# A two-layer graph network: both edge networks as plain fp32 matmul pairs in the two row halves of the array

## The chip, the cores and the metric

One core of one Trainium2 chip runs the whole program. The metric is the device time of one execution in microseconds (us); the number shown is the median of three runs.

## The reference

The graph has 3125 nodes and 103125 edges. The first layer makes, for every edge, a weight matrix out of the edge's own 48 features with a small network, and multiplies the gathered node row by it. It does so twice (pass 1 with network 0, pass 2 with network 1), with a mean over the edges of each node and a normalisation behind each:

```python
def _edge_weights(edge_attr, w1, b1, w2, b2):
    h = relu(edge_attr @ w1 + b1)          # 48 -> 48
    return h @ w2 + b2                     # 48 -> 16*16 + 16*4 = 320
w = _edge_weights(edge_attr, fc0_w1, fc0_b1, fc0_w2, fc0_b2)
msg_s = einsum('ei,eij->ej', x[dst], wa);  msg_v = einsum('ei,eij,ec->ejc', x[dst], wb, sh1)
out = seg_mean(concat(msg_s, msg_v), src);  s0, v0 = normalised parts of out
w = _edge_weights(edge_attr, fc1_w1, fc1_b1, fc1_w2, fc1_b2)
msg = einsum(s0[dst], wa) + einsum(v0[dst], sh1, wb);  node1 = seg_mean(msg, src)
```

The second layer is a relational convolution: rows are gathered, weighted by edge and relation, and summed by destination, again twice (passes 3 and 4).

## The kernel before

The edges are cut into 202 groups of 512 (`GROUPS`), each of four tiles of 128 edges (`TILE_G`). Four passes run over all groups, one after the other; `n` = 0 to 3 is the pass in the code. Every engine has its own program and waits on semaphores; buffers that change with the group come in twos (`b` = g % 2) or, for gathered rows, in fours (`RING`).

Pass 1, for one group g:

- SyncE loads the transposed edge features `attr_s[b]` (L266).
- GpSimd issues four indirect DMAs (L324) that gather the node rows of the group's edges into `rows[r]`. Behind them it makes one subtraction (L336), `cut[64:113] = hid - cut[0:49]`. It does the gathers of g before the subtraction of g and the gathers of g+1 behind it.
- TensorE makes the hidden values of **both** networks with one fp32 matmul, 512 columns wide (`make_hidden`, L382): network 0 comes out in PSUM rows 0 to 48 and network 1 in rows 64 to 112 (`H1AT` = 64).
- ScalarE rectifies them twice (L586, L587): into `cut[0:49]`, rounded to fp32r, and into `hid`, all 113 rows in fp32. It then stores network 1's rows to `hid_d` for pass 2 (L592).
- TensorE makes the 320 weights of each edge (`make_weights`, L391). The stationary operand is `cut`, which holds the rounded top of the hidden values in rows 0 to 48 and the rest (what GpSimd subtracted) in rows 64 to 112. Two fp32r matmuls per tile, with `w2a_top` and `w2a_rest`, accumulate: eight for a group.
- VectorE multiplies the weights by the gathered rows (`products`, L777, twice), sums (L795), makes the vector part (L799), splits the messages into three bf16 parts (L735, L751), makes one-hot arrays by comparison (L747 `low`, four a group, 784 wide; L744 `dseg`) and stacks parts and one-hots (L761, three a group).
- ScalarE makes further one-hots by Abs and Relu and two of the casts of the parts.
- TensorE adds the messages of group g-2 into the node sums in PSUM banks 0 and 1 (`scatter`, L370, six bf16 matmuls of 392 columns per tile), and counts edges by relation in bank 2 with one matmul of 196 columns per tile (L374).

TensorE's order in a step of pass 1 (`step1`) is: weights of g, hidden values of g+2, scatter of g-2. VectorE's order is: `first_rest` of g-1, both products of g, `second_rest` of g-1 (one-hots and L751), the sums, the first stack, L799, the other two stacks. VectorE never waits for TensorE's scatter in the order of the code other than through the double buffers.

In pass 2 there is no hidden layer: SyncE loads the stored rows into `hid[b][64:113]` (L278), and `make_weights` makes one plain fp32 matmul per tile, which shows as two matmul records, out of 113 rows (rows 0 to 63 meet zero weights). Pass 2 gathers from `row_d`, passes 3 and 4 from tables `y1_d` and `y2_d`.

The start: GpSimd clears `cut`, `w1_s`, `w2a_s`, `w2b_s` and `attr_s` (L308 to L312), and SyncE waits for that before it loads the weights. VectorE splits the weights of network 0 into top and rest (L805, L806).

Of the kernel before, what the change touches and what calls it, by code (L numbers as in the profile page):

```python
# [45 lines left out]
def gnn_kernel(nc, x, dst, src, typ, attr, vec, w1, fcb, w2a, w2b, bn0, bn1, rw1, rr1, rb1, rw2, rr2, rb2,  # L46
# [5 lines left out]

    hid_d = nc.dram_tensor("hid_d", (GROUPS, HROWS, GROUP), f32, kind="Internal").ap()
    row_d = nc.dram_tensor("row_d", (NPAD, FT), f32, kind="Internal").ap()
# [4 lines left out]
    with ctx:  # L59
# [10 lines left out]
        k16, k32 = sb("k16", [P, K_END], f16), sb("k32", [P, Q_END])  # L70
        w1_s, fcb_s = sb("w1_s", [P, H1AT + HROWS]), sb("fcb_s", [H1AT + HROWS, 1])
        w2a_s, w2b_s = sb("w2a_s", [H1AT + HROWS, NW1]), sb("w2b_s", [H1AT + HROWS, NW1])
# [5 lines left out]
        rr2_s = sb("rr2_s", [P, 2, 8, NS])  # L78

        w2a_top, w2a_rest = sb("w2a_top", [H1AT + HROWS, NW1], f32r), sb("w2a_rest", [H1AT + HROWS, NW1], f32r)  # L80

# [15 lines left out]

        attr_s = [sb(f"attr{b}", [P, GROUP]) for b in range(2)]
        hid = [sb(f"hid{b}", [H1AT + HROWS, GROUP]) for b in range(2)]

        cut = [sb(f"cut{b}", [H1AT + HROWS, GROUP], f32r) for b in range(2)]
        rows = [sb(f"rows{r}", [P, TILE_G * RT]) for r in range(RING)]
# [18 lines left out]
        sq = sb("sq", [P, LO4])  # L121
        zeros = sb("zeros", [P, LO8], bf16)
        cdt = sb("cdt", [P, LO16])
# [10 lines left out]
        PS = ctx.enter_context(nc.psum_tensor("PS", [P, 8, 512], f32))  # L134
        ACC, CNT, HP, WP = 0, 2, 3, 4

# [5 lines left out]
        s_hid, s_relu, s_hst = sem("hidden_made"), sem("hidden_rectified"), sems("hidden_stored")  # L142
        s_cut, s_wcut = sem("hidden_rest_left"), sem("weights_cut")
        s_w = [sem(f"weights_made{n}") for n in range(2)]
# [12 lines left out]
        s_late, s_yact, s_rest = sem("late_loaded"), sem("odd_table_rows_made"), sem("second_pass_arrays")  # L157
        s_clear, s_dif, s_hold = sem("operands_cleared"), [sem(f"distances_made{n}") for n in range(4)], sem("scalar_may_go")

# [75 lines left out]
        def _(eng):  # L235
            eng.dma_start(vec_s, vec).then_inc(s_edge, 16)
            for t, s in ((typ_i, typ), (src_i, src), (dst_i, dst)):
                eng.dma_start(t[:, :], s).then_inc(s_edge, 16)
            eng.wait_ge(s_clear, 1)


            for t, s in ((k16, cst16), (w1_s[0:FD], w1), (fcb_s, fcb), (w2a_s[0:HROWS], w2a),
                         (w2a_s[H1AT:H1AT + HROWS], w2a), (w2b_s[H1AT:H1AT + HROWS], w2b)):
                eng.dma_start(t[:, :], s).then_inc(s_small, 16)
# [17 lines left out]
            def pass1(g, b):  # L262
                if not first(g):
                    eng.wait_ge(s_hid, g - 1)
                at = ds(g * GROUP, GROUP) if not isinstance(g, int) else slice(g * GROUP, (g + 1) * GROUP)
                eng.dma_start(attr_s[b][0:FD, :], attr[:, at]).then_inc(s_in[0][b], 16)  # L266
            groups(eng, pass1)
# [3 lines left out]
            for b in range(2):  # L271
                eng.wait_ge(s_hst[b], 16 * STEPS)

            def pass2(g, b):
                if not first(g):
                    eng.wait_ge(s_w[1], 2 * (g - 1))
                at = ds(g, 1) if not isinstance(g, int) else slice(g, g + 1)
                eng.dma_start(hid[b][H1AT:H1AT + HROWS, :], hid_d[at, :, :].rearrange("a k n -> k (a n)")).then_inc(s_in[1][b], 16)  # L278

# [26 lines left out]
        def _(eng):  # L306

            for t in (cut[0], cut[1]):  # L308
                eng.memset(t[:, :].bitcast(f32), 0.0)
            for t in (w1_s, w2a_s, w2b_s, attr_s[0], attr_s[1]):  # L310
                last = eng.memset(t[:, :], 0.0)
            last.then_inc(s_clear, 1)  # L312
            for t in (rw1_s, rw2_s):
# [46 lines left out]
        def _(eng):  # L360
            mm = nc.tensor.matmul
            eng.wait_ge(s_small, 96)

            def scatter(n, g, b, cols, lo, halves):

                eng.wait_ge(s_stk[n], g + 1)
                for u in range(TILE_G):
                    for part_ in range(3):
                        for half in range(halves):
                            last = mm(PS[0:cols, ACC + half, 0:LO8], stk[b][:, part_, u * cols:(u + 1) * cols],  # L370
                                      low[b][:, u, half * LO8:(half + 1) * LO8], start=False, stop=True,
                                      skip_group_check=True)
                    if n == 0:
                        last = mm(PS[:, CNT, 0:LO16], dseg[b][:, u, :], dlow[b][:, u, :], start=False, stop=True,  # L374
                                  skip_group_check=True)
# [8 lines left out]
            def make_weights(n, g, rows_, weights):  # L384
# [22 lines left out]
            for half in range(2):  # L407
                mm(PS[:, ACC + half, 0:LO8], zeros[:, 0:P], zeros[:, 0:LO8], start=True, stop=True, skip_group_check=True)
            mm(PS[:, CNT, 0:LO16], zeros[:, 0:P], zeros[:, 0:LO16], start=True, stop=True, skip_group_check=True)\
                .then_inc(s_scat[0], 1)  # L410
            make_hidden(0, 0)
            make_hidden(1, 1)
            eng.wait_ge(s_wcut, 1)
            pipelined(eng, step1)
# [99 lines left out]
        def _(eng):  # L514
# [5 lines left out]
            act(norm[:, :], norm[:, :], ACT.Sqrt).then_inc(s_rt, 1)  # L520
            eng.wait_ge(s_small, 96)

# [56 lines left out]
            def rectify(g, b):  # L579
                eng.wait_ge(s_hid, g + 1)  # L580
                if not first(g):
                    eng.wait_ge(s_cut, g - 1)
                    eng.wait_ge(s_hst[b], 16 * (turn(g, b) - 1))
                    eng.wait_ge(s_w[0], 2 * (g - 1))

                act(cut[b][0:HROWS, :], PS[0:HROWS, HP, :], ACT.Relu, bias=fcb_s[0:HROWS, 0:1])  # L586
                act(hid[b][:, :], PS[0:H1AT + HROWS, HP, :], ACT.Relu, bias=fcb_s[:, 0:1]).then_inc(s_relu, 1)  # L587

            def store_hidden(g, b):
                eng.wait_ge(s_relu, g + 1)  # L590
                at = ds(g, 1) if not isinstance(g, int) else slice(g, g + 1)
                eng.dma_start(hid_d[at, :, :].rearrange("a k n -> k (a n)"), hid[b][H1AT:H1AT + HROWS, :])\  # L592
                   .then_inc(s_hst[b], 16)
# [63 lines left out]
        def _(eng):  # L657
# [64 lines left out]

            eng.wait_ge(s_small, 96)
            eng.wait_ge(s_rt, 3)
# [57 lines left out]
            def pass1(g, b, r, k_):  # L782
# [63 lines left out]
            for name, value in (("sum", NODE_SUM1), ("sq", NODE_SQ1), ("var", NODE_VAR1), ("bn", NODE_BN1)):  # L846
                next(stage)
                at(name, value)
                if name == "sum":
                    link(v.tensor_scalar(cdt[:, :], PS[:, CNT, 0:LO16], 1.0, None, ALU.max))  # L850
                    link(v.reciprocal(cdt[:, :], cdt[:, :]))
# [228 lines left out]
```

## Time and profile before

| | us |
|---|---|
| median of three runs | 4637.07 (4634.69 to 4642.57) |
| the profiled execution's own time | 4637.13 |
| its span | 4635.3 |
| busy: PE / PEld | 3698.0 / 2243.3 |
| busy: DVE / ACT / POOL | 3598.2 / 3169.5 / 3498.0 |

PE is TensorE's matmuls, PEld its weight loads, DVE VectorE, ACT ScalarE, POOL GpSimd. Read a busy share with care: records of consecutive instructions overlap (a matmul's record holds its way through the array), so that an engine with records from end to end can still have a little room. The distance between the starts of two instructions is the better measure of what one costs its engine. Pass 1 lies between some 40 and 1383 us of the span, pass 2 between 1408 and some 2450, passes 3 and 4 behind it.

### The profile page before, as it was taken

The numbers are of one execution on the slowest core, as the hardware profiler recorded it, in microseconds if no ns is written. First come the engines' busy times: TensorE is split into PE (matmuls) and PEld (weight loads), VectorE is DVE, ScalarE is ACT, GpSimd is POOL, SyncE is SP. The second block draws the span as 40 slices with busy tenths as digits, with TensorE's granted clock in tenths as the row PEclk, the third lists the DMA queues.
The fourth block names the chain that finished last, engine by engine and source line by source line (L and its number), as shares of the span: only waits on it lengthen the run. The fifth ranks groups of instructions, "written<-read, shape, count | busy, mean of one in ns | idle before, by whom it ended". The sixth has DMA issues, their size and how long they took to land.

```text
span 4635.3 us, 82752 instructions
## 1 busy us (share of the span) xinstructions
PE 3698.0 (80%) x19086; PEld 2243.3 (48%) x19086; DVE 3598.2 (78%) x10206; ACT 3169.5 (68%) x8508; POOL 3498.0 (75%) x3449
## 2 busy tenths in 40 slices
PE   6999999999996888888886877777777555556655
PEld 4777777777763455455453444444444222222222
DVE  8999999999998999999995666666665455555555
ACT  6999999999986999999994444444443444444443
POOL 6888888888866777777774777777775777777776
PEclk9999999999998999999998999999999788887787
DMA  2211121122212222222221000000001000000000
GB/s 54 35 35 35 35 36 35 35 35 35 36 34 29 34 34 34 33 34 33 33 34 40 13 12 13 13 13 13 13 13 24 7 6 7 7 6 7 7 7 7
DMA packets 157840, 111.70 MB, mean 24 GB/s; under 512 B 69153, under 2 KB 127540, under 8 KB 157672
## 3 DMA queue, kind: packets, MB, share of 16 engines
q0 software_dynamic: 103424, 41.58, 9.8%
q1 hardware_dynamic: 39914, 49.03, 3.8%
q10 hardware_dynamic: 14462, 20.73, 1.5%
q14 instruction: 36, 0.29, 0.0%
q8 instruction: 4, 0.07, 0.0%
HBM read 85.36 MB, written 25.74 MB: 24 GB/s over the span
## 4 chain that ended last, share of the span: by engine, by line
POOL 42%; DVE 29%; issue 21%; DMA 4%; PE 2%; DVEq 2%; ACT 0%; POOLq 0%; SPq 0%; ACTq 0%
POOL rows L324 42%; DVE low L747 8%; DVE prod L777 6%; DVE stk L761 4%; DVE msg L795 4%; DMA rows<-row_d,ysb 3%; DVE msg L895 1%; DVE dseg L744 1%; DVE part L751 1%; DVE rest L735 1%; PE PS L370 1%; DVEq L747 1%; DVEq L744 0%; PE PS L391 0%; PE PS L479 0%
## 5 line engine op out<-in xcount | busy, mean ns | idle before, releaser
L370 PE MATMUL PS<-low,stk 128*128 128x392 bf16 (+1 forms) x12120 | 2176.6, 331 | 407.0 <-DVE stk L761 406.8
L324 POOL DMA_INDIRECT rows<-y_d,cidx_i x1616 | 1587.2, 982 | 567.9 <-issue 491.9
L370 PEld LDWEIGHTS PS<-low,stk 128*128 128x128 bf16 (+1 forms) x12120 | 1274.4, 111 | 1347.2 <-DVE stk L761 753.3
L567 ACT ACTIVATE part<-rest 128x64 bf16<-128x64 f32 (+2 forms) x808 | 222.1, 275 | 1178.9 <-DVE rest L735 1176.9
L324 POOL DMA_INDIRECT rows<-row_d,ysb x808 | 796.8, 986 | 297.0 <-issue 220.6
L324 POOL DMA_INDIRECT rows<-in_x,ysb x808 | 848.3, 1050 | 219.7 <-issue 216.0
L502 PE MATMUL PS<-low,stk 128*128 128x392 bf16 x2424 | 605.3, 417 | 432.1 <-DVE stk L761 432.1
L761 DVE TENSOR_TENSOR stk<-high,part 128x512 bf16<-128x512 bf16 (+1 forms) x2424 | 902.2, 413 | 14.5
L956 DVE TENSOR_TENSOR msg<-rows,we 128x128 f32<-128x128 f32 (+1 forms) x404 | 109.9, 272 | 907.9 <-DMA rows<-y_d,cidx_i 907.9
L502 PEld LDWEIGHTS PS<-low,stk 128*128 128x128 bf16 x2424 | 270.5, 118 | 767.0 <-DVE stk L761 529.7
L533 ACT ACTIVATE dist<-k,s_hi 128x116 bf16<-128x116 f16 (+1 forms) x1616 | 624.4, 386 | 20.3 <-DVE early L714 15.2
L777 DVE TENSOR_TENSOR prod<-PS,rows 128x640 f32<-128x640 f32 x808 | 623.4, 810 | 3.7 <-PE PS L391 3.7
L747 DVE TENSOR_SCALAR low<-k,d_lo 128x784 bf16<-128x784 f16 (+1 forms) x1616 | 526.8, 385 | 0.0
L533 ACT ACTIVATE dist<-k,d_hi 128x128 bf16<-128x128 f16 x1616 | 513.0, 388 | 0.0
L557 ACT ACTIVATE high<-dist 128x512 bf16<-128x512 bf16 (+1 forms) x808 | 494.0, 611 | 19.6 <-PE PS L370 10.3
L747 DVE TENSOR_SCALAR low<-k,s_lo 128x784 bf16<-128x784 f16 (+1 forms) x1010 | 490.2, 501 | 0.0
L391 PE MATMUL PS<-w2b_s,hid 113*128 113x320 f32 x1616 | 472.9, 435 | 13.6 <-DVE prod L777 13.6
L542 ACT ACTIVATE ldist<-k,s_lo 128x392 bf16<-128x392 f16 x606 | 367.2, 606 | 0.0
L391 PEld LDWEIGHTS PS<-w2b_s,hid 113*128 113x128 f32 x1616 | 303.8, 191 | 127.2 <-issue 16.5
L536 ACT ACTIVATE ddist<-k,d_lo 128x196 bf16<-128x196 f16 x808 | 363.4, 450 | 0.0
L895 DVE TENSOR_REDUCE msg<-prod 128x32 f32<-128x640 f32 x404 | 310.0, 807 | 0.0
L795 DVE TENSOR_REDUCE msg<-prod 128x40 f32<-128x640 f32 x404 | 309.3, 804 | 0.0
(148 smaller groups left out, 3608.2 us busy)
## 6 DMA issues: line engine op xcount, KB each, us to landing
rows<-y_d,cidx_i POOLq DMA_INDIRECT x1616, 2.3
hid_d<-hid ACTq DMA_DIRECT2D x202, 98.0 KB
hid<-hid_d SPq DMA_DIRECT2D x202, 98.0 KB
attr<-in_attr SPq DMA_DIRECT2D x202, 96.0 KB, 2.1
rows<-in_x,ysb POOLq DMA_INDIRECT x808
rows<-row_d,ysb POOLq DMA_INDIRECT x808, 2.9
y_d<-ysb SPq DMA_DIRECT2D x4, 784.0 KB
y_d<-ysb SPq DMA_DIRECT2D x8, 196.0 KB
```

The lines of the kernel that those rows point to most:

```text
L324: eng.indirect_dma_start(rows[r][:, u * (width + room) + room:(u + 1) * (width + room)], None, table, bass.IndirectOffsetOnAxis(idx[:, g * ...
L370: last = mm(PS[0:cols, ACC + half, 0:LO8], stk[b][:, part_, u * cols:(u + 1) * cols], low[b][:, u, half * LO8:(half + 1) * LO8], start=Fal ...
L391: last = mm(PS[:, WP + 2 * h + u, 0:NW1], rows_[:, (2 * h + u) * P:(2 * h + u + 1) * P], w2, start=m == 0, stop=m == len(weights) - 1)
L502: last = mm(PS[:, 2, 0:LO8], stk[b][:, part_, u * P:(u + 1) * P], low[b][:, u, 0:LO8], start=False, stop=True, skip_group_check=True)
L533: last = act(dist[:, u * cols:(u + 1) * cols], k16[:, kcol:kcol + cols], ACT.Abs, bias=hi[:, tile(g, u)], scale=-1.0)
L536: last = act(ddist[:, u, :], k16[:, K_IOTA:K_IOTA + LO16], ACT.Abs, bias=d_lo16[:, tile(g, u)], scale=-1.0)
L542: last = act(ldist[:, u, :], k16[:, K_IOTA:K_IOTA + LO8], ACT.Abs, bias=s_lo8[:, tile(g, u)], scale=-1.0)
L557: act(high[b][:, 0:TILE_G * cols], dist[:, 0:TILE_G * cols], ACT.Relu, bias=1.0, scale=-1.0)\
L747: v.tensor_scalar(low[b][:, u, 0:width], k16[:, K_IOTA:K_IOTA + width], lo[:, tile(g, u)], None, ALU.is_equal)
L761: last = v.tensor_tensor(stk[b][:, m, 0:w * a].rearrange("p (t h f) -> p t h f", h=a, f=f), high[b][:, 0:w * a].rearrange("p (t h f) -> p ...
L777: v.tensor_tensor(prod[:, h, :].rearrange("p (t j i) -> p t j i", t=2, j=nj), PS[:, WP + 2 * h:WP + 2 * h + 2, 0:NW1].rearrange("p t (j i) ...
L795: v.tensor_reduce(mv[:, 2 * h:2 * h + 2, 0:NV + NS], pv, AX, ALU.add).then_inc(s_red[0], 1)
```

## The change

- Every group's features are stored by the host as two halves: tiles 0 and 2 (even) in rows 0 to 47 and tiles 1 and 3 (odd) in rows 64 to 111, 256 columns each. `make_hidden` becomes two fp32 matmuls of 256 columns, one per row half, into two PSUM banks. The odd half's first-layer weights have the two networks exchanged, so that network 0's hidden values stand in rows 0 to 48 for the even tiles and in rows 64 to 112 for the odd ones.
- ScalarE rectifies 128 rows by 256 columns twice, into `hid_e` and `hid_o`, and stores the two pieces of network 1 with two DMAs of 64 rows instead of one of 49.
- `make_weights` makes one plain fp32 matmul of 49 rows per tile in **both** passes: the even tile in rows 0 to 48, the odd tile in rows 64 to 112, alternating. The weights `w2a_s` and `w2b_s` stand in both halves.
- The top and rest (`cut`, `w2a_top`, `w2a_rest`), the subtraction on GpSimd, the split on VectorE and the clears at the start are gone. TensorE waits for ScalarE where it waited for GpSimd.
- The bank of the counts is needed for the hidden values, so the counts move beside the sums in banks 0 and 1, 98 columns in each: two matmuls of 98 columns per tile for one of 196.

```diff
-        w2a_top, w2a_rest = sb("w2a_top", ..., f32r), sb("w2a_rest", ..., f32r)
+        attr_s = [sb(f"attr{b}", [H1AT + FD, HALF]) for b in range(2)]
+        hid_e = [sb(f"hid_e{b}", [P, HALF]) for b in range(2)]
+        hid_o = [sb(f"hid_o{b}", [P, HALF]) for b in range(2)]
+        hid = [sb(f"hid{b}", [P, HALF]) for b in range(2)]
-        ACC, CNT, HP, WP = 0, 2, 3, 4
+        ACC, HP, WP = 0, 2, 4
+        COUNTS = PS[:, ACC:ACC + 2, LO8:LO8 + LO16 // 2]
 ...
@@ sync: loads
-            eng.wait_ge(s_clear, 1)
 ...
@@ gpsimd, pass 1
                 gather(0, g, dst_i, x, NS)
-                eng.wait_ge(s_relu, g + 1)
-                b = g % 2
-                nc.gpsimd.tensor_tensor(cut[b][H1AT:H1AT + HROWS, :], hid[b][0:HROWS, :], cut[b][0:HROWS, :].bitcast(f32),
-                                        ALU.subtract).then_inc(s_cut, 1)
@@ tensor
                     if n == 0:
-                        last = mm(PS[:, CNT, 0:LO16], dseg[b][:, u, :], dlow[b][:, u, :], start=False, stop=True, ...)
+                        for half in range(2):
+                            last = mm(COUNTS[:, half, :], dseg[b][:, u, :],
+                                      dlow[b][:, u, half * (LO16 // 2):(half + 1) * (LO16 // 2)], ...)
 ...
-                mm(PS[0:H1AT + HROWS, HP, :], w1_s[:, :], attr_s[b][:, :], start=True, stop=True).then_inc(s_hid, 1)
+                for half in range(2):
+                    at = slice(half * H1AT, half * H1AT + FD)
+                    last = mm(PS[:, HP + half, 0:HALF], w1_s[at, :], attr_s[b][at, :], start=True, stop=True)
+                last.then_inc(s_hid, 1)
 ...
-                        for m, w2 in enumerate(weights):
-                            last = mm(PS[:, WP + 2 * h + u, 0:NW1], rows_[:, (2 * h + u) * P:(2 * h + u + 1) * P],
-                                      w2, start=m == 0, stop=m == len(weights) - 1)
+                        t, first_row = rows_[u]
+                        at = slice(first_row, first_row + HROWS)
+                        last = mm(PS[:, WP + 2 * h + u, 0:NW1], t[at, h * P:(h + 1) * P], w2[at, :],
+                                  start=True, stop=True)
 ...
-                eng.wait_ge(s_cut, g + 1)
-                make_weights(0, g, cut[b], [w2a_top[:, :], w2a_rest[:, :]])
+                eng.wait_ge(s_relu, g + 1)
+                make_weights(0, g, [(hid_e[b], 0), (hid_o[b], H1AT)], w2a_s)
 ...
-                make_weights(1, g, hid[b], [w2b_s[:, :]])
+                make_weights(1, g, [(hid[b], H1AT), (hid[b], 0)], w2b_s)
@@ scalar
-                act(cut[b][0:HROWS, :], PS[0:HROWS, HP, :], ACT.Relu, bias=fcb_s[0:HROWS, 0:1])
-                act(hid[b][:, :], PS[0:H1AT + HROWS, HP, :], ACT.Relu, bias=fcb_s[:, 0:1]).then_inc(s_relu, 1)
+                act(hid_e[b][:, :], PS[:, HP, 0:HALF], ACT.Relu, bias=fcb_s[:, 0:1])
+                act(hid_o[b][:, :], PS[:, HP + 1, 0:HALF], ACT.Relu, bias=fcb_s[:, 1:2]).then_inc(s_relu, 1)
 ...
-                eng.dma_start(hid_d[at, :, :]..., hid[b][H1AT:H1AT + HROWS, :]).then_inc(s_hst[b], 16)
+                eng.dma_start(hid_d[at, 0, :, :]..., hid_o[b][0:H1AT, :]).then_inc(s_hst[b], 16)
+                eng.dma_start(hid_d[at, 1, :, :]..., hid_e[b][H1AT:P, :]).then_inc(s_hst[b], 16)
@@ vector
-            step(v.tensor_copy(w2a_top[:, :], w2a_s[:, :]))
-            v.tensor_tensor(w2a_rest[:, :], w2a_s[:, :], w2a_top[:, :].bitcast(f32), ALU.subtract).then_inc(s_wcut, 1)
```

## Rows read from the trace of the kernel before

**Rows 1.** The page's part 4: shares of the span in the chain that ended last.

```profile
POOL 42%; DVE 29%; issue 21%; DMA 4%; PE 2%; DVEq 2%; ACT 0%; POOLq 0%; SPq 0%; ACTq 0%
```

**Rows 2.** Busy time by stretch: from:to, length, PE, PEld, DVE, ACT, POOL, PE clock, DMA share, GB/s.

```profile
60.00:320.00 260.00, 259.98 (x1506) 189.73 (x1505) 260.00 (x633) 248.26 (x673) 217.17 (x198) 1.00 0.21 36
...
1450.00:1700.00 250.00, 210.73 (x979) 126.03 (x978) 241.83 (x686) 235.67 (x537) 190.58 (x196) 1.00 0.24 34
...
2550.00:3500.00 950.00, 755.59 (x4369) 412.42 (x4367) 583.64 (x1818) 417.90 (x1275) 728.72 (x727) 1.00 0.07 13
3600.00:4600.00 1000.00, 589.57 (x2364) 263.47 (x2364) 522.89 (x1974) 431.64 (x1381) 759.56 (x790) 0.81 0.07 7
```

**Rows 3.** VectorE's timeline, one group of pass 1: start us, duration us, what.

```profile
802.44 0.26 DVE L735 TENSOR_TENSOR rest<-msg,part 128x116 f32<-128x116 f32 x1
...
804.09 1.29 DVE L747 TENSOR_SCALAR low<-k,s_lo 128x784 bf16<-128x784 f16 x2
805.31 0.24 DVE L744 TENSOR_SCALAR dseg<-k,d_seg 128x128 bf16<-128x128 f16 x1
...
809.02 0.26 DVE L735 TENSOR_TENSOR rest<-msg,part 128x116 f32<-128x116 f32 x1
```

**Rows 4.** VectorE's timeline, the last whole group of pass 1.

```profile
1368.44 0.27 DVE L735 TENSOR_TENSOR rest<-msg,part 128x116 f32<-128x116 f32 x1
...
1370.09 0.74 DVE L747 TENSOR_SCALAR low<-k,s_lo 128x784 bf16<-128x784 f16 x2
1370.76 0.24 DVE L744 TENSOR_SCALAR dseg<-k,d_seg 128x128 bf16<-128x128 f16 x1
...
1374.47 0.27 DVE L735 TENSOR_TENSOR rest<-msg,part 128x116 f32<-128x116 f32 x1
```

**Rows 5.** GpSimd's timeline: one group of pass 1, and the last subtraction.

```profile
803.53 1.29 POOL L336 TENSOR_TENSOR cut<-hid,cut 49x512 fp32r<-49x512 f32 x1
804.98 1.02 POOL L324 DMA_INDIRECT rows<-in_x,ysb  x1 [0.16 <-issue]
...
810.11 1.30 POOL L336 TENSOR_TENSOR cut<-hid,cut 49x512 fp32r<-49x512 f32 x1
...
1362.96 1.28 POOL L336 TENSOR_TENSOR cut<-hid,cut 49x512 fp32r<-49x512 f32 x1
```

**Rows 6.** TensorE's timeline, the same group of pass 1.

```profile
802.57 1.20 PE L370 MATMUL PS<-low,stk 128*116 128x392 bf16 x6
...
803.61 0.25 PE L374 MATMUL PS<-dlow,dseg 128*128 128x196 bf16 x1
...
803.69 1.16 PE L370 MATMUL PS<-low,stk 128*116 128x392 bf16 x6
...
806.87 0.39 PE L391 MATMUL PS<-w2a_top,cut 113*128 113x320 f32 x1
...
808.13 1.02 PE L382 MATMUL PS<-attr,w_s 128*113 128x512 f32 x2
...
809.15 0.54 PE L370 MATMUL PS<-low,stk 128*116 128x392 bf16 x2
```

**Rows 7.** TensorE's groups of pass 1 by form: busy us, mean ns of one.

```profile
L370 PE MATMUL PS<-low,stk 128*116 128x392 bf16 x4825 | 892.9, 331 | 3.4 <-DVE stk L761 3.2
...
L382 PE MATMUL PS<-attr,w_s 128*113 128x512 f32 x394 | 201.4, 591 | 0.0
```

**Rows 8.** TensorE's timeline, one group of pass 2.

```profile
2001.39 2.16 PE L370 MATMUL PS<-low,stk 128*128 128x392 bf16 x12 [0.55 <-DVE stk L761]
2003.39 2.32 PE L391 MATMUL PS<-w2b_s,hid 113*128 113x320 f32 x8
```

**Rows 9.** ScalarE's timeline, the same group of pass 1.

```profile
803.84 0.67 ACT L586 ACTIVATE cut<-PS,fcb_s 49x512 fp32r<-49x512 f32 x1
804.40 0.67 ACT L587 ACTIVATE hid<-PS,fcb_s 113x512 f32<-113x512 f32 x1
804.97 0.38 ACT L533 ACTIVATE dist<-k,s_hi 128x116 bf16<-128x116 f16 x1
```

**Rows 10.** The timeline of the start, GpSimd's first subtraction and the first product.

```profile
41.21 1.26 POOL L336 TENSOR_TENSOR cut<-hid,cut 49x512 fp32r<-49x512 f32 x1 [26.45 <-ACT hid L587]
...
44.47 0.82 DVE L777 TENSOR_TENSOR prod<-PS,rows 128x640 f32<-128x640 f32 x1 [3.50 <-PE PS L391]
```

More of the change, by code:

```diff
@@ L28 @@
 NW1 = (NS + NV) * NS
+HALF = GROUP // 2
 H1AT = 64
@@ L157, in gnn_kernel @@
         s_late, s_yact, s_rest = sem("late_loaded"), sem("odd_table_rows_made"), sem("second_pass_arrays")
-        s_clear, s_dif, s_hold = sem("operands_cleared"), [sem(f"distances_made{n}") for n in range(4)], sem("scalar_may_go")
+        s_dif, s_hold = [sem(f"distances_made{n}") for n in range(4)], sem("scalar_may_go")
         def k(col, n, rows_=P):
@@ L238, in _ @@
                 eng.dma_start(t[:, :], s).then_inc(s_edge, 16)
-            eng.wait_ge(s_clear, 1)
-            for t, s in ((k16, cst16), (w1_s[0:FD], w1), (fcb_s, fcb), (w2a_s[0:HROWS], w2a),
-                         (w2a_s[H1AT:H1AT + HROWS], w2a), (w2b_s[H1AT:H1AT + HROWS], w2b)):
+            for t, s in ((k16, cst16), (w1_s, w1), (fcb_s, fcb), (w2a_s[0:HROWS], w2a),
+                         (w2a_s[H1AT:H1AT + HROWS], w2a), (w2b_s[0:HROWS], w2b),
+                         (w2b_s[H1AT:H1AT + HROWS], w2b)):
                 eng.dma_start(t[:, :], s).then_inc(s_small, 16)
@@ L264, in pass1 @@
                     eng.wait_ge(s_hid, g - 1)
-                at = ds(g * GROUP, GROUP) if not isinstance(g, int) else slice(g * GROUP, (g + 1) * GROUP)
-                eng.dma_start(attr_s[b][0:FD, :], attr[:, at]).then_inc(s_in[0][b], 16)
+                at = ds(g, 1) if not isinstance(g, int) else slice(g, g + 1)
+                eng.dma_start(attr_s[b][:, :], attr[at, :, :].rearrange("a k n -> k (a n)")).then_inc(s_in[0][b], 16)
             groups(eng, pass1)
@@ L271, in _ @@
             for b in range(2):
-                eng.wait_ge(s_hst[b], 16 * STEPS)
+                eng.wait_ge(s_hst[b], 32 * STEPS)
             def pass2(g, b):
@@ L306, in _ @@
         def _(eng):
[L308 to L312, printed above, removed]
             for t in (rw1_s, rw2_s):
@@ L361, in _ @@
             mm = nc.tensor.matmul
-            eng.wait_ge(s_small, 96)
+            eng.wait_ge(s_small, 112)
             def scatter(n, g, b, cols, lo, halves):
@@ L373, in scatter @@
                     if n == 0:
-                        last = mm(PS[:, CNT, 0:LO16], dseg[b][:, u, :], dlow[b][:, u, :], start=False, stop=True,
-                                  skip_group_check=True)
+                        for half in range(2):
+                            last = mm(COUNTS[:, half, :], dseg[b][:, u, :],
+                                      dlow[b][:, u, half * (LO16 // 2):(half + 1) * (LO16 // 2)],
+                                      start=False, stop=True, skip_group_check=True)
                 last.then_inc(s_scat[n], 1)
@@ L381, in make_hidden, with make_weights @@
                     eng.wait_ge(s_relu, g)
-                mm(PS[0:H1AT + HROWS, HP, :], w1_s[:, :], attr_s[b][:, :], start=True, stop=True).then_inc(s_hid, 1)
-            def make_weights(n, g, rows_, weights):
+                for half in range(2):
+                    at = slice(half * H1AT, half * H1AT + FD)
+                    last = mm(PS[:, HP + half, 0:HALF], w1_s[at, :], attr_s[b][at, :], start=True, stop=True)
+                last.then_inc(s_hid, 1)
+            def make_weights(n, g, rows_, w2):
                 for h in range(2):
@@ L407, in _ @@
             for half in range(2):
-                mm(PS[:, ACC + half, 0:LO8], zeros[:, 0:P], zeros[:, 0:LO8], start=True, stop=True, skip_group_check=True)
-            mm(PS[:, CNT, 0:LO16], zeros[:, 0:P], zeros[:, 0:LO16], start=True, stop=True, skip_group_check=True)\
-                .then_inc(s_scat[0], 1)
+                last = mm(PS[:, ACC + half, 0:LO8 + LO16 // 2], zeros[:, 0:P], zeros[:, :], start=True, stop=True,
+                          skip_group_check=True)
+            last.then_inc(s_scat[0], 1)
             make_hidden(0, 0)
             make_hidden(1, 1)
-            eng.wait_ge(s_wcut, 1)
             pipelined(eng, step1)
@@ L591, in store_hidden @@
                 at = ds(g, 1) if not isinstance(g, int) else slice(g, g + 1)
-                eng.dma_start(hid_d[at, :, :].rearrange("a k n -> k (a n)"), hid[b][H1AT:H1AT + HROWS, :])\
+                eng.dma_start(hid_d[at, 0, :, :].rearrange("a k n -> k (a n)"), hid_o[b][0:H1AT, :])\
+                   .then_inc(s_hst[b], 16)
+                eng.dma_start(hid_d[at, 1, :, :].rearrange("a k n -> k (a n)"), hid_e[b][H1AT:P, :])\
                    .then_inc(s_hst[b], 16)
@@ L721, in later_arrays @@
                 eng.wait_ge(s_rest, 1)
-            eng.wait_ge(s_small, 96)
+            eng.wait_ge(s_small, 112)
             eng.wait_ge(s_rt, 3)
@@ L1040 @@
     x[:NODES] = a["x"]
-    attr = np.zeros((FD, slots), np.float32)
-    attr[:, :EDGES] = a["edge_attr_48"].T
-    w1 = np.zeros((FD, H1AT + HROWS), np.float32)
-    fcb = np.zeros((H1AT + HROWS, 1), np.float32)
-    for n, at in ((0, 0), (1, H1AT)):
-        w1[:, at:at + FD] = a[f"L0_gnn_fc{n}_w1"]
-        fcb[at:at + FD, 0] = a[f"L0_gnn_fc{n}_b1"]
-        fcb[at + FD, 0] = 1
+    flat = np.zeros((FD, slots), np.float32)
+    flat[:, :EDGES] = a["edge_attr_48"].T
+    flat = flat.reshape(FD, GROUPS, 2, 2, P)
+    attr = np.zeros((GROUPS, H1AT + FD, HALF), np.float32)
+    w1 = np.zeros((H1AT + FD, P), np.float32)
+    fcb = np.zeros((P, 2), np.float32)
+    for o in range(2):
+        attr[:, o * H1AT:o * H1AT + FD] = flat[:, :, :, o].transpose(1, 0, 2, 3).reshape(GROUPS, FD, HALF)
+        for n in range(2):
+            at = (n ^ o) * H1AT
+            w1[o * H1AT:o * H1AT + FD, at:at + FD] = a[f"L0_gnn_fc{n}_w1"]
+            fcb[at:at + FD, o] = a[f"L0_gnn_fc{n}_b1"]
+            fcb[at + FD, o] = 1
     def weights(n):
```

20 lines of the change are left out of this document (7 added, 13 removed).

## The prediction

> **What bounds the kernel now.** I began with the page's chain of waits. GpSimd's gathers and their issue hold 63% of it and VectorE 29%, TensorE 2% [rows 1]. That is a mean over four passes, so the next view is the busy time by stretch [rows 2]. In pass 1 VectorE and TensorE have records over the whole 260 us, ScalarE over 248, GpSimd over 217 with only short issue gaps between. Behind pass 1 GpSimd's gathers set the pace: TensorE falls to 84%, 80% and 59%. The change touches the work of passes 1 and 2 only, and in pass 2 only TensorE's part of it.
>
> So the question is what limits a group of pass 1. Its length stands in VectorE's timeline: from L735 at 802.44 to L735 at 809.02 is 6.58 us [rows 3], and nothing in between waits. But one piece is stretched: the first two comparisons L747 take 1.22 us from start to start of what follows (804.09 to 805.31). GpSimd's subtraction runs from 803.53 to 804.82, across them [rows 5]. The trace holds the experiment too: the last subtraction is at 1362.96 [rows 5], and the next whole group on VectorE has none. There the same two comparisons take 0.67 us (1370.09 to 1370.76) and the group takes 6.03 us (1368.44 to 1374.47) [rows 4]. The difference, 0.55 us, is what VectorE loses to the subtraction in each group.
>
> TensorE comes next. From the start of the scatter at 802.57 to the first weight matmul at 806.87 is 4.30 us; weights and hidden values take until the next scatter at 809.15, 2.28 us, 6.58 in all [rows 6]. Of these the hidden matmuls' records end at 809.15, and a record holds a tail of 331 - 163 = 168 ns behind its streaming (163 ns is the start-to-start distance in the run of six, 0.98 us for six) [rows 6, 7]. So TensorE waits some 0.16 us for the stack, and its own work is about 6.42 us. It is the second bound, 0.16 us below the first. Taking VectorE's 0.55 us away is therefore worth 0.16 us a group if TensorE's work stays as it is; whether more comes depends on TensorE's new work.
>
> **The change part by part.** I take 199 groups in the steady state (58.7 to 1368.4 us at 6.58).
>
> VectorE: 6.58 becomes 6.03 as its floor. The bound from the other side is that gathers disturb it as the subtraction did. In the group of rows 4 no gather runs any more, in that of rows 3 they do; but all that is not the two comparisons takes 6.58 - 1.22 = 5.36 us in the one and 6.03 - 0.67 = 5.36 in the other, so gathers cost it nothing that shows, and I take 6.03.
>
> GpSimd: a group is now 6.58 us (803.53 to 810.11), of which subtraction and its issue take 1.45 (to 804.98) [rows 5]. Left are 5.13 us, below VectorE's. It runs ahead until the ring of four is full. Its waits there are harmless: the rows are gathered up to four groups early.
>
> ScalarE: the two Relus take 0.56 and 0.57 us from start to start at 512 columns [rows 9]; at 256 columns each costs between half of that and all of it. It falls by 0 to 0.57 us from at most 6.28 (248.26 of 260 busy) [rows 2]; hidden by VectorE either way. The second store is issued by its sequencer; if it delayed an activation by 0.1 us there is still room. The DMA engines are 21% busy [rows 2], and a load of features is issued one group ahead of its use, so more and smaller packets are hidden.
>
> TensorE, counts: one matmul of 196 columns takes 803.61 to 803.69, 0.08 us [rows 6]. Two of 98 stream the same columns; I charge 0.02 us for each extra start, 0.08 a group. Below: 0. Above: a further whole 0.08 per tile, 0.32.
>
> TensorE, one plain fp32 matmul of 320 columns: pass 2 shows eight records in 2.32 us, so (2.32 - 0.43) / 7 = 0.27 us a record, two records a matmul, 0.54 us [rows 8]. The fp32r pair of now costs 0.31 us a tile: 806.87 to 808.13 for four tiles, 1.26 us [rows 6]. Hidden values: two records 0.43 us apart (1.02 - 0.59) [rows 6, 7], so 0.86 us of streaming; at 256 columns a record is 0.21 us.
>
> No row of this trace shows two matmuls in different row halves. The bounds:
> - Not side by side at all: weights 4 x 0.54 = 2.16, hidden 0.86, together 3.02.
> - Perfectly side by side: 1.08 + 0.43 = 1.51.
> - Between: each fp32 matmul is two records in order. If matmuls start in program order, the even tile's second record waits for its first, and only the odd tile's first record runs beside it; then the odd tile's second beside the next even tile's first. Eight weight records become five steps of 0.27 = 1.35, and the hidden ones, chained on, add two steps of 0.21: 1.77.
>
> I take 1.77, as the order of instructions is given by the code. Against today's 1.26 + 0.86 = 2.12 of the same work it saves 0.35 us. TensorE's group becomes 6.42 - 0.35 + 0.08 = 6.15. Two changes between whole-array and half-array work each group cost something; I put 0.05 us in all for it, 6.20. Their bounds are 0 and twice (one tail of 0.17 us and a weight load that can't be made ahead, 0.1), 0.5.
>
> The Trainium skill has rules on both sides. "TensorE: Matmul & The Clock Gate", Part 3, says that matmuls in distinct row groups start within a few nanoseconds of each other; no row here shows it, and by it the pair could reach the second bound. "TensorEngine Tiling (Array Packing)", Key Properties, says that changing the tiling mode, and not just the tile, drains TensorE; no row here shows that either, and it speaks against this change, which changes mode twice a group.
>
> Sum for pass 1: 6.58 - 6.20 = 0.38 us, times 199 = 76 us. TensorE becomes the bound, VectorE waits a little for weights.
>
> Start: the first product comes 3.26 us after the start of the subtraction [rows 10]; without its 1.26 us and the split of the weights about 2 us go. The clears were done long before they mattered. Pass 2: TensorE's matmuls shrink, but it waits for the stack already [rows 8] and VectorE and the gathers set the time: 0, at worst a few us up or down. The load of 128 rows is made a group ahead. Passes 3 and 4 are untouched.
>
> Total: 4637.1 - 76 - 2 = 4559, I say 4560. The profiled execution's own time, against which I sum, is the median of the runs within 0.1 us.
>
> **The rivals.**
>
> *VectorE is the bound (pairs nearly perfect).* TensorE's group is then 6.42 - 0.61 + 0.08, about 5.9, and VectorE's 6.03 decides: 0.55 x 199 + 2 = 111 us, 4526. For it: rows 4 measured the 6.03. Against it: the two records of an fp32 matmul share a row half.
>
> *The changes of mode cost what a drain costs.* TensorE must let the old work out before it loads weights for the new: two tails of 0.17 us, or 0.27 us each with an exposed load. 6.15 + 0.34 = 6.49 up to 6.15 + 0.54 = 6.69: 4617 to 4657, middle about 4637. Rows 6 show such an exposed load already where the scatter starts behind its wait, which speaks for a part of it being paid today. By the skill's rule on tiling modes this is what would happen.
>
> *No overlap: slower.* The pair runs one after the other. TensorE's group is 6.42 + (3.02 - 2.12) + 0.08 = 7.40, everything else waits for it: 0.82 x 199 = 163, less 2, 4798. It decides from the point where TensorE's group passes 6.58, that is where weights and hidden values with their mode changes take over 2.2 us where 1.77 is counted. For it: no row shows overlap, and each plain fp32 record of rows 8 streams alone.
>
> *The change does not free VectorE,* because gathers that run ahead now stretch the comparisons: the group stays at 6.4 to 6.6, about 4625.
>
> **How the numbers follow.** Forecast 35%, VectorE bound 23%, mode changes 23% (split: a third faster, a fifth within, the rest slower), no overlap 15%, not freed 4%. What this kernel's measurement can tell from no change is about 0.2%, 9 us. Faster by more: 35 + 23 + 8 + 3 = 69%. Within: 6%. Slower: 25%. The range from 4515 to 4680 leaves out the case without overlap alone. The forecast's own range is 4540 to 4585.
>
> **What would show it.** In the changed trace: VectorE's two comparisons at 0.67 us; matmuls of L391's new line whose records overlap in pairs, the eight of a group within some 1.6 us; a group between L735 and L735 of 6.2 us; VectorE waiting for weights (idle before the products) by some 0.15 us. Wrong, if the eight start 0.27 us apart, or if a gap of 0.2 us or more stands ahead of the first weight matmul and of the scatter, or if pass 2 changes its length.

## The result and the profile after

The changed kernel takes 4566.6 us (median of four runs, 4559.5 to 4567.7) where the kernel before, run beside it, takes 4636.3. The ratio is 0.984, 95% interval 0.983 to 0.986. Run again later on another occasion it was 0.985 (0.983 to 0.987). The forecast was 4560. The profiled execution has a span of 4565.8 us, 69.5 less than before.

The chain of waits and the busy time by stretch answer to [rows 1] and [rows 2]:

```profile
POOL 42%; PE 28%; issue 15%; DVE 10%; DMA 4%; DVEq 0%; ACT 0%; POOLq 0%; SPq 0%; ACTq 0%
```

```profile
60.00:320.00 260.00, 260.00 (x1842) 190.23 (x1841) 254.57 (x666) 246.54 (x708) 174.03 (x167) 1.00 0.26 45
...
1350.00:1600.00 250.00, 182.07 (x946) 90.90 (x947) 238.98 (x674) 230.49 (x524) 190.86 (x195) 0.90 0.26 40
```

TensorE has taken VectorE's place in the chain (28% against 2%, VectorE 10% against 29%). In pass 1 VectorE has a little idle time now, GpSimd much (174 of 260 us against 217). In pass 2 TensorE's matmul time falls from 210.7 to 182.1 us of 250, and the pass is no shorter: its first gather to its last takes 1041.7 us before and 1041.5 after. The gain lies ahead of it: pass 2's first gather starts at 1415.4 us before and at 1340.7 after, 74.7 us earlier. TensorE waits for VectorE's stack in a group of pass 2, before by 0.55 us [rows 8] and now by more:

```profile
2004.04 2.16 PE L359 MATMUL PS<-low,stk 128*128 128x392 bf16 x12 [1.46 <-DVE stk L756]
```

VectorE's timeline of one group of pass 1, against [rows 3] and [rows 4]:

```profile
802.32 0.26 DVE L730 TENSOR_TENSOR rest<-msg,part 128x116 f32<-128x116 f32 x1
...
802.67 1.55 DVE L772 TENSOR_TENSOR prod<-PS,rows 128x640 f32<-128x640 f32 x2
...
804.15 0.75 DVE L742 TENSOR_SCALAR low<-k,s_lo 128x784 bf16<-128x784 f16 x2
...
804.82 0.24 DVE L739 TENSOR_SCALAR dseg<-k,d_seg 128x128 bf16<-128x128 f16 x1
...
808.53 0.26 DVE L730 TENSOR_TENSOR rest<-msg,part 128x116 f32<-128x116 f32 x1
```

In the kernel before, the products of the group of [rows 3] start here:

```profile
802.63 1.54 DVE L777 TENSOR_TENSOR prod<-PS,rows 128x640 f32<-128x640 f32 x2
```

And one of GpSimd's gathers in the changed kernel:

```profile
804.50 1.01 POOL L317 DMA_INDIRECT rows<-in_x,ysb  x1 [1.10 <-DVE prod L772]
```

The group is 6.21 us long, 0.37 less than before. The two comparisons take 0.67 us (804.15 to 804.82), as in the last group of the kernel before, although the gather begins in the middle of them. The products start 0.35 us behind L730's start, where they started 0.19 behind it: VectorE waits 0.16 us for the weights of its own group.

TensorE's timeline of the same group, against [rows 6]:

```profile
801.82 0.53 PE L386 MATMUL PS<-w2a_s,hid_e 49*128 49x320 f32 x1
...
801.83 0.53 PE L386 MATMUL PS<-w2a_s,hid_o 49*128 49x320 f32 x1
...
802.19 0.43 PE L386 MATMUL PS<-w2a_s,hid_e 49*128 49x320 f32 x1
...
803.00 0.60 PE L375 MATMUL PS<-attr,w_s 48*128 48x256 f32 x4
...
803.53 1.20 PE L359 MATMUL PS<-low,stk 128*116 128x392 bf16 x6
...
804.57 0.25 PE L364 MATMUL PS<-dlow,dseg 128*128 128x98 bf16 x2
...
804.66 1.17 PE L359 MATMUL PS<-low,stk 128*116 128x392 bf16 x6
...
805.66 0.25 PE L364 MATMUL PS<-dlow,dseg 128*128 128x98 bf16 x2
...
807.85 0.25 PE L364 MATMUL PS<-dlow,dseg 128*128 128x98 bf16 x2
...
808.03 0.53 PE L386 MATMUL PS<-w2a_s,hid_e 49*128 49x320 f32 x1
```

In the kernel before, the last counts ahead of the weights stand here:

```profile
806.85 0.25 PE L374 MATMUL PS<-dlow,dseg 128*128 128x196 bf16 x1
```

An even and an odd record start 0.01 us apart, and the next pair starts 0.37 and then 0.27 us later: the pairs run wholly side by side. The eight weight records take 1.18 us (801.82 to 803.00), the hidden ones 0.53 (to 803.53). From the start of the last counts to the first weight matmul it is 0.18 us (807.85 to 808.03), where it was 0.02 before (806.85 to 806.87). From this scatter to the next one (803.53 to 809.74) it is 6.21 us, and the profile shows no wait for VectorE's stack in it.

### The profile page after: what moved, and what is told of

Same layout as the page of the kernel before. It is cut to its first block, busy times and chain, and to the rows that moved or that the text cites. A ratio compares the mean times of both kernels' runs of the same rounds, so it can differ in the third digit from the quotient of the medians.

```text
span 4565.8 us, 85458 instructions
## 1 busy us (share of the span) xinstructions
PE 3519.6 (77%) x20297; PEld 2055.8 (45%) x20297; DVE 3506.8 (77%) x10204; ACT 3098.4 (68%) x8508; POOL 3240.2 (71%) x3240
## 4 chain that ended last, share of the span: by engine, by line
POOL 42%; PE 28%; issue 15%; DVE 10%; DMA 4%; DVEq 0%; ACT 0%; POOLq 0%; SPq 0%; ACTq 0%
POOL rows L317 42%; PE PS L359 19%; PE PS L386 6%; DVE prod L772 3%; DMA rows<-row_d,ysb 3%; PE PS L375 2%; DVE msg L888 2%; PE PS L364 2%; DVE stk L756 1%; DVE low L742 0%; PE PS L473 0%; DVE rest L730 0%; DVE uvec L863 0%; DVE we L873 0%; DVE part L746 0%
## 5 line engine op out<-in xcount | busy, mean ns | idle before, releaser
L359 PE MATMUL PS<-low,stk 128*128 128x392 bf16 (+1 forms) x12120 | 2256.3, 338 | 509.4 <-DVE stk L756 508.8
L317 POOL DMA_INDIRECT rows<-y_d,cidx_i x1616 | 1591.5, 985 | 569.0 <-issue 491.8
L742 DVE TENSOR_SCALAR low<-k,s_lo 128x784 bf16<-128x784 f16 (+1 forms) x1010 | 380.5, 394 | 0.0
L558 ACT ACTIVATE part<-msg 128x64 bf16<-128x64 f32 (+2 forms) x808 | 220.1, 272 | 113.5 <-DVE msg L794 54.8
L386 PE MATMUL PS<-w2b_s,hid 49*128 49x320 f32 x1616 | 280.7, 467 | 17.6 <-DVE prod L772 17.6
```

What stands on the lines that cost most here:

```text
L317: eng.indirect_dma_start(rows[r][:, u * (width + room) + room:(u + 1) * (width + room)], None, table, bass.IndirectOffsetOnAxis(idx[:, g * ...
L386: last = mm(PS[:, WP + 2 * h + u, 0:NW1], t[at, h * P:(h + 1) * P], w2[at, :], start=True, stop=True)
L742: v.tensor_scalar(low[b][:, u, 0:width], k16[:, K_IOTA:K_IOTA + width], lo[:, tile(g, u)], None, ALU.is_equal)
```

## The experiments

Each ran beside the kernel before. That took 4649.7 us beside experiments 1 to 3 and the first half of 4, 4650.9 beside the second half of 4 and experiments 5 and 6, and 4645.6 beside experiment 7, so ratios are compared across them. The changed kernel's own is 0.984 to 0.985.

**1. The kernel before without the subtraction.**

```diff
-                eng.wait_ge(s_relu, g + 1)
-                nc.gpsimd.tensor_tensor(cut[b][H1AT:...], hid[b][0:HROWS, :], cut[b][0:HROWS, :], ALU.subtract)
...
-                eng.wait_ge(s_cut, g + 1)
+                eng.wait_ge(s_relu, g + 1)
```

> The kernel before without GpSimd's subtraction: TensorE waits for ScalarE's Relu, and the rest half of cut (rows 64 to 112) stays zero, so the small remainder of the hidden values is left out of network 0. Every matmul stays as it was. Theory A (VectorE's loss to the subtraction set the 6.58 us group, and TensorE's own 6.42 us was second): the two comparisons take 0.67 us instead of 1.22 and the group falls to 6.42 us, so 4605 us. Rival B (VectorE's loss is the whole story and TensorE has more room than I read): group 6.03 us, 4527 us. Rival C (TensorE already bound the group; the stretched comparisons were only slack): 6.58 us, 4637 us.

Measured: 4608.7 us, ratio 0.991 (0.989 to 0.993), 41 us less. TensorE's timeline:

```profile
803.12 1.16 PE L366 MATMUL PS<-low,stk 128*116 128x392 bf16 x6
...
807.35 0.25 PE L370 MATMUL PS<-dlow,dseg 128*128 128x196 bf16 x1
807.38 0.39 PE L387 MATMUL PS<-w2a_top,cut 113*128 113x320 f32 x1
...
808.64 1.02 PE L378 MATMUL PS<-attr,w_s 128*113 128x512 f32 x2
809.50 0.82 PE L366 MATMUL PS<-low,stk 128*116 128x392 bf16 x4
```

The group is 6.38 us (803.12 to 809.50) and TensorE has no gap in it. Theory A stands: removing the subtraction gives what room TensorE had, 0.20 us a group (0.16 was expected), and TensorE is the bound behind it. Taken alone, this is more than half of the change's gain.

**2. The change without the row halves.**

```diff
-                make_weights(0, g, cut[b], [w2a_top[:, :], w2a_rest[:, :]])
+                make_weights(0, g, hid[b], [w2a_s[:, :]])      # rows 64 to 112 of w2a_s are zero
...
-                act(cut[b][0:HROWS, :], PS[0:HROWS, HP, :], ACT.Relu, ...)
```

One Relu is left of the two, and the subtraction, the top and the rest are gone.

> The kernel before with network 0's weights made as network 1's are: one plain fp32 matmul of 113 rows per tile out of hid, zero weights in rows 64 to 112, no top and rest, no subtraction, one Relu instead of two; the hidden layer stays one matmul of 512 columns. It is the change without the row halves. Theory A (the row halves carry the change): TensorE's group is 6.42 + (2.16 - 1.26) = about 7.3 us, 4637 + 0.74 x 199 = 4784 us. Rival B (the gain came from freeing GpSimd and ScalarE, and fp32 itself is cheap enough): at or under 6.4 us, 4600 us or less.

Measured: 4798.7 us, ratio 1.032 (1.030 to 1.034), 149 us more.

```profile
800.92 1.16 PE L366 MATMUL PS<-low,stk 128*116 128x392 bf16 x6
...
805.24 2.34 PE L387 MATMUL PS<-w2a_s,hid 113*128 113x320 f32 x8
807.41 1.02 PE L378 MATMUL PS<-attr,w_s 128*113 128x512 f32 x2
808.28 1.16 PE L366 MATMUL PS<-low,stk 128*116 128x392 bf16 x6
```

The group is 7.36 us. The eight records follow one another and take 2.17 us. Plain fp32 is a loss of its own; the row halves turn it.

**3. The changed kernel with an idle subtraction on GpSimd.**

```diff
                 gather(0, g, dst_i, x, NS)
+                eng.wait_ge(s_relu, g + 1)
...
+                nc.gpsimd.tensor_tensor(idle_out[H1AT:...], idle_a[0:HROWS, :], idle_b[0:HROWS, :], ALU.subtract)
```

> The changed kernel with a subtraction of the old form and size put back on GpSimd behind each group's gathers; it works on constant scratch and nobody uses its result. Theory A (removing it was needed, because it holds VectorE up by 0.55 us): VectorE's group is 6.03 + 0.55 = 6.58 us and the time is back at 4635 to 4640 us. Rival B (in the changed kernel VectorE waits 0.16 us for weights anyway and the subtraction falls beside other work): the group stays between 6.2 and 6.3 us, 4567 to 4585 us.

Measured: 4651.4 us, ratio 1.000 (0.999 to 1.001): the whole gain is gone. VectorE's timeline:

```profile
802.89 0.27 DVE L740 TENSOR_TENSOR rest<-msg,part 128x116 f32<-128x116 f32 x1
...
804.55 1.30 DVE L752 TENSOR_SCALAR low<-k,s_lo 128x784 bf16<-128x784 f16 x2
...
809.49 0.27 DVE L740 TENSOR_TENSOR rest<-msg,part 128x116 f32<-128x116 f32 x1
```

The group is 6.60 us, the two comparisons are stretched again, and nobody reads the subtraction's result. Theory A stands: it is the subtraction's running that costs, not a wait for it. The comparisons take 1.23 us (804.55 to 805.78), 0.56 more than in the changed kernel, and the group is 0.57 us above the 6.03 us of [rows 4]. Without the subtraction's removal the faster pairs are worth nothing.

**4. The hidden layer's matmuls in the middle of the scatter**, in the changed kernel and, as a control, in the kernel before:

```diff
-                    make_hidden(g + 2, b)
-                    scatter(0, g - 2, b, M1, LO4, 2)
+                    scatter(0, g - 2, b, M1, LO4, 2, lambda: make_hidden(g + 2, b))   # called behind tile 1
```

> The changed kernel with the hidden layer's matmuls moved into the middle of the scatter (behind its second tile), so that TensorE goes from whole-array to half-array work and back twice in a group instead of once. Theory A (each way costs what the trace shows around the weights and the hidden values, about 0.16 us in and 0.14 us out): group 6.21 + 0.30 = 6.51 us, 4567 + 60 = 4627 us. Rival B (the gaps come from fp32 weight loads at the edges of a block, not from the change of halves): the same cost also appears when the same move is made in the kernel before. Rival C: no cost, 4567 us.

> The control for the run before it: the kernel before, with its one whole-array hidden matmul moved into the middle of the scatter in the same way. Theory A (only a change between whole-array and half-array work costs): TensorE's work stays 6.42 us and the group 6.58 us, 4637 us. Rival B (any block of fp32 matmuls between bf16 ones pays 0.3 us at its edges): TensorE's work is 6.7 us, 4637 + 0.14 x 199 = 4665 us.

Measured: 4694.0 us, ratio 1.009 (1.008 to 1.011), and 5037.0 us, ratio 1.083 (1.081 to 1.085). Neither is near any expectation: both times come from something I had left out. The changed kernel's waits between 200 and 1200 us, and then those of the kernel before with the move:

```profile
ACT hid_e L582 <- PE PS L377: 137.8, 147, 1.3
```

```profile
POOL cut L336 <- ACT hid L590: 249.9, 59, 4.2
ACT cut L589 <- PE PS L384: 220.6, 59, 3.7
DVE rest L738 <- ACT part L567: 212.5, 59, 3.6
```

ScalarE rectifies in the middle of its step, ahead of the one-hots and the casts of the parts. When the hidden values come two tiles later, ScalarE stands, and VectorE and (before) the subtraction stand behind it. The times decide nothing on the mode change. The timelines around the moved matmuls still do, first of the changed kernel, then of the one before:

```profile
802.02 0.25 PE L366 MATMUL PS<-dlow,dseg 128*128 128x98 bf16 x2
802.20 0.70 PE L377 MATMUL PS<-attr,w_s 48*128 48x256 f32 x4
802.84 1.20 PE L361 MATMUL PS<-low,stk 128*116 128x392 bf16 x6
```

```profile
802.58 0.25 PE L376 MATMUL PS<-dlow,dseg 128*128 128x196 bf16 x1
802.66 1.04 PE L384 MATMUL PS<-attr,w_s 128*113 128x512 f32 x2
803.53 1.16 PE L372 MATMUL PS<-low,stk 128*116 128x392 bf16 x6
```

From the start of the counts to the next scatter it is 0.82 us with half-array work, of which 0.43 are the streaming of the hidden matmuls and 0.09 the counts; with whole-array work it is 0.95 us, of which 0.86 and 0.08. Left are 0.30 and 0.01 us. An fp32 block between bf16 ones costs next to nothing over the whole array, and 0.30 us in the two halves. That is the 0.30 that Theory A of the first half had expected, read from the timeline and not from the time.

**5. The changed kernel without the counts.**

```diff
-                    if n == 0:
-                        for half in range(2):
-                            last = mm(COUNTS[:, half, :], dseg[b][:, u, :], dlow[b][:, u, ...], ...)
```

> The changed kernel with the count matmuls left out (the edge counts by relation stay zero, so the later layer's weights are wrong). It takes 8 matmuls of 98 columns, 0.09 us a tile and 0.37 us a group, off TensorE and nothing off the others. Theory A (TensorE bounds the changed group at 6.21 us and VectorE's 6.03 is next): 6.21 falls to 6.03 us, 4567 - 36 = 4531 us. Rival B (VectorE's chain with the weights of its own group bounds it, whatever TensorE does elsewhere): 6.2 us, 4565 us.

Measured: 4540.6 us, ratio 0.976 (0.975 to 0.978), 34 us less than the kernel of experiment 6, which ran beside the same kernel before, and by the ratios 38 to 40 us less than the changed kernel.

```profile
805.02 0.27 DVE L725 TENSOR_TENSOR rest<-msg,part 128x116 f32<-128x116 f32 x1
...
811.05 0.27 DVE L725 TENSOR_TENSOR rest<-msg,part 128x116 f32<-128x116 f32 x1
```

The group is 6.03 us. Theory A stands: TensorE bounds the changed pass 1, and VectorE's floor is where the last group of [rows 4] put it.

**6. Even, even, odd, odd.**

```diff
-                for h in range(2):
-                    for u in range(2):
...
+                for u in range(2):
...
+                    for h in range(2):
                         last = mm(PS[:, WP + 2 * h + u, 0:NW1], t[at, h * P:(h + 1) * P], w2[at, :], ...)
```

TensorE now waits for both products of the group before ahead of the four, and the semaphore that releases VectorE's first product comes with the third matmul of the program, the first odd one, where it came with the second.

> The changed kernel with the four weight matmuls of a group in the order even, even, odd, odd, where it had even, odd, even, odd. Theory A (a matmul starts when its row half is free, but starts stay in program order): only the second even and the first odd overlap, about 1.5 to 1.6 us for the four instead of 1.18, and VectorE gets its first pair of weights late as well: group 6.6 to 6.8 us, 4640 to 4680 us. Rival B (each half runs its own matmuls as they come, without regard to the order): the four still take 1.2 us, the group 6.2 to 6.3 us, 4567 to 4585 us.

Measured: 4574.7 us, ratio 0.983 (0.982 to 0.985), within noise of the changed kernel's own.

```profile
803.29 0.53 PE L386 MATMUL PS<-w2a_s,hid_e 49*128 49x320 f32 x1
803.30 0.53 PE L386 MATMUL PS<-w2a_s,hid_o 49*128 49x320 f32 x1
803.66 0.43 PE L386 MATMUL PS<-w2a_s,hid_e 49*128 49x320 f32 x1
803.67 0.43 PE L386 MATMUL PS<-w2a_s,hid_o 49*128 49x320 f32 x1
```

Theory A falls, rival B stands: even and odd records start together although two even matmuls stand ahead of the first odd one in the program. By these records, starts don't keep the program's order across row halves, which is what my 1.77 us had assumed. All four matmuls take 1.18 us as before (803.29 to 804.47, the start of the hidden ones), which they could not with the odd half waiting for two even matmuls.

VectorE shows something that I had overlooked:

```profile
804.31 0.27 DVE L731 TENSOR_TENSOR rest<-msg,part 128x116 f32<-128x116 f32 x1
804.68 1.56 DVE L773 TENSOR_TENSOR prod<-PS,rows 128x640 f32<-128x640 f32 x2
```

The first product starts 1.39 us behind the first weight record, where in the changed kernel it is 0.85 (801.82 to 802.67). It again stands idle just before (0.37 us behind L731, for 0.19 without a wait), so VectorE is released 0.54 us later, the length of one matmul. Had the end of the first odd matmul been signalled as soon as its records end, it would have been no later than before. So it was signalled only when the second even matmul, which stands ahead of it in the program, had ended too: the starts leave the program's order, the signals of the ends don't seem to. It costs no time here, as TensorE sets the length of the group.

**7. One column in half the array, and in the whole.** A matmul of a single column of zeros in the middle of each scatter, over 64 rows and over 128. It begins a new accumulation in a bank that holds sums, so those sums are not kept in either; the work is otherwise the same.

```diff
+                    if n == 0 and u == 2:
+                        mm(PS[:, ACC, 500:501], zeros[0:64, 0:P], zeros[0:64, 0:1], start=True, stop=True, ...)
```

> The changed kernel with one bf16 matmul of a single column and 64 rows (zeros, into an unused PSUM column) put into the middle of each group's scatter. It streams nothing to speak of, but TensorE must go from whole-array to half-array work and back, and nothing else in the kernel waits for it. Theory A (the going and coming costs 0.30 us, as the rows around the hidden values showed in the kernel with them moved): TensorE's group 6.21 + 0.30 + 0.03 = 6.54 us, 66 us above the changed kernel. Rival B (the cost is that of fp32 weight loads): at most 0.1 us a group, under 20 us above it.

> The control: the same one-column matmul over all 128 rows, so without a change of mode. Theory A: only the start and the weight load of one more matmul, 0.03 to 0.08 us a group, 6 to 16 us above the changed kernel. Rival B (any inserted matmul costs as much as the half-array one): equal to the run before.

> The changed kernel itself, unchanged, on the same chip, as the base of the two runs before it: ratio to the kernel before 0.984, as measured.

Measured: 4623.1, 4583.8 and 4575.0 us; ratios 0.995 (0.993 to 0.996), 0.987 (0.985 to 0.988) and 0.985 (0.983 to 0.987). TensorE's timelines, half and whole:

```profile
802.03 0.25 PE L367 MATMUL PS<-dlow,dseg 128*128 128x98 bf16 x2
802.21 0.17 PE L358 MATMUL PS<-zeros 64*128 64x1 bf16 x1
802.32 1.20 PE L362 MATMUL PS<-low,stk 128*116 128x392 bf16 x6
803.36 0.25 PE L367 MATMUL PS<-dlow,dseg 128*128 128x98 bf16 x2
```

```profile
804.76 0.25 PE L367 MATMUL PS<-dlow,dseg 128*128 128x98 bf16 x2
804.85 0.16 PE L358 MATMUL PS<-zeros 128*128 128x1 bf16 x1
804.88 1.18 PE L362 MATMUL PS<-low,stk 128*116 128x392 bf16 x6
805.90 0.25 PE L367 MATMUL PS<-dlow,dseg 128*128 128x98 bf16 x2
```

Per group the half-array column costs 48 / 199 = 0.24 us and the whole-array one 9 / 199 = 0.04. For one column, going to half the array and back is therefore 0.20 us: 0.09 on the way in (0.18 against 0.09), 0.08 on the way out (0.11 against 0.03) and 0.02 in the first tile behind. The trace's weight loads fit this: in the control they start 0.05 us and 0.03 us ahead of the column's matmul and of the next tile's, and with the half-array column each starts together with its matmul. Theory A holds in kind; its 66 us were too much for this work.

The changed kernel's own fp32 block pays more. Behind the start of the last counts it has 0.18 us for 0.09, its first pair of weight records takes 0.37 us for 0.27 (801.82 to 802.19), its hidden records 0.53 for 0.43, and the first tile of the scatter 1.04 for 1.00: 0.10 us each but for the last, 0.33 us in all. The kernel of experiment 1, all whole-array, has 0.03 us for 0.08 there and 0.23 us for 0.15 between its first two weight records, 0.03 in all. So 0.20 us of the 0.33 are shown to be the change of halves. What the other 0.13 are is open: no run takes them apart.

## Why the prediction came out right, step by step

*The subtraction holds VectorE up by 0.55 us.* Right. Putting it back alone returned the time (experiment 3), and with TensorE relieved the group falls to the 6.03 us that [rows 4] gave (experiment 5).

*TensorE is second, at 6.42 us.* Right; 6.38 measured (experiment 1), 0.04 less. By [rows 6, 7] the distance in the run of six is (1.16 - 0.331) / 5 = 0.166 us and not 0.163, and the tail 0.165, which changes nothing that counts.

*Weights and hidden values in 1.77 us, staggered.* Too dear by 0.26. The pairs overlap wholly: 4 x 0.27 + 0.43 = 1.51 us of streaming. The step that failed is the assumption that matmuls start in program order across the halves; experiment 6 shows that they do not. The rule of the Trainium skill that I had named, "TensorE: Matmul & The Clock Gate", Part 3, says of distinct row groups that their matmuls start within a few nanoseconds of each other; the trace agrees (0.01 us). The same part says that matmuls start and end strictly in program order; experiment 6 differs from it on the starts, and there the measurement decides; on the ends, VectorE's release agrees with it.

*Mode changes 0.05 us.* Too cheap by far. One column pays 0.20 us for the round trip (experiment 7), and the edges of the kernel's own block hold 0.33 us, of which 0.13 may be something else. In the terms of my sum the price is what is left when the other terms are put in as measured: 6.21 - (6.38 - 0.61 + 0.04) = 0.40 us, 0.35 more than I charged. (The 0.61 are 2.12 - 1.51. The 0.40 are above 0.33 mostly because the kernel before has only 0.02 or 0.03 us between its last counts and its weights, and that was in the 6.38.) It was inside my bounds of 0 and 0.5. The rival with two tails of 0.17 us each, 0.34, was nearer than I was, and its time did not come because it rests on the same 1.77 us for the pairs. "TensorEngine Tiling (Array Packing)" of the Trainium skill, Key Properties, says that a change of mode drains TensorE; experiment 7 agrees in kind, at 0.20 us for both ways together.

*Counts 0.08 us.* Measured 0.04: a tile takes 1.09 us (804.57 to 805.66) where it took 1.08, four times.

So the 6.20 us was right by luck: 0.26 too much for the pairs and 0.04 each for TensorE's own work and the counts stand against 0.35 too little for the edges. That TensorE becomes the bound, with VectorE's 6.03 us behind it, was right for the reasons given; how TensorE's 6.20 us come about was not. From experiment 1's 6.38 us the trace builds 6.21 thus: from the last counts to the next scatter 1.89 us (807.85 to 809.74) instead of 2.15 (807.35 to 809.50), less 0.26; and the scatter with its counts, up to the start of the last of them, 4.32 (803.53 to 807.85) instead of 4.23 (803.12 to 807.35), plus 0.09.

*The sum.* Pass 1: (6.58 - 6.21) x 199 = 74 us, predicted 76. The start: the first product comes at 43.48 us instead of 44.47, 1 us and not 2. Together 75, and the trace has 74.7 at pass 2's first gather. Taken in this order, 0.20 x 199 = 40 us are the subtraction's removal and 0.17 x 199 = 34 us the row halves. In the other order the row halves alone are worth nothing (experiment 3), and the removal brings the whole.

*Pass 2: nothing.* Right, 1041.7 and 1041.5 us, although TensorE's matmul time fell by 29 us in 250 and its granted clock is 0.90 in the stretch above, a mean between its two levels of 1.2 and 2.4 GHz, where it was 1.00, the upper one, in a like stretch before: TensorE waits for the stack there either way, now for 1.46 us in the group shown.

The span gained 69.5 us, not 74.7. The other 5 lie behind pass 2, mostly in passes 3 and 4, whose code is the same: from their first gather to their last it is 2105.1 us before and 2109.2 after, and the gathers' own busy time there is 1587.2 and 1591.5 us. In the seven kernels of experiments 1 to 6, with this code unchanged too, that stretch took between 2113.8 and 2118.5 us. I take the 4 us for such a variation; nothing here shows a cause.

*The rivals.* No overlap was priced at 4798 for a group of 7.40 us; the kernel that has none (experiment 2) has 7.36 us and takes 4798.7, beside a kernel before that is 13 us slower in that session. VectorE as the bound was 0.18 us away and appears once TensorE loses its counts; the same run shows that gathers running ahead don't hold VectorE up, which was the last rival. The 0.20 us of the change of halves are about the whole of that 0.18: without them TensorE's group would be 6.01 us by the numbers above, and VectorE's 6.03 us would decide. So they cost this kernel at most 0.18 x 199 = 36 us. No run here does without them.

## What to carry to other kernels

Before pricing a faster engine, look for the operation that another engine's work stretches, and for a place in the same trace where that work is missing; the last group of a loop often is one. Two fp32 matmuls of 48 or 49 rows took the time of one when they stood in the two row halves, but a block of them between whole-array matmuls paid 0.33 us at its edges here, and even a block of one column 0.20. So gather such work into one block, and charge its edges. When a producer is moved later in one engine's order, look at where the consumer stands in its own engine's order: in experiment 4 that cost far more than the thing measured.

## What the runs showed of the hardware

- Even and odd matmuls started 0.01 us apart even when the program had two of one half in front, and VectorE was released by the third matmul of that program 0.54 us later than by the second of the other.
- A change from whole-array to half-array work and back cost 0.20 us in all for a single column of bf16; the edges of the fp32 block over the halves hold 0.33 us, those of fp32 and fp32r work over the whole array 0.01 to 0.03.
- An idle GpSimd subtraction of 49 x 512 in fp32, 1.3 us long, cost VectorE 0.57 us a group; a gather on GpSimd that began in the middle of the same two comparisons left them at 0.67 us.
